# A one-core Perceiver layer: new instruction orders on all engines, and the self-attention bias as an fp32 product with the identity

## The diff under test

The bias is added by VectorE in the middle of the masking, is kept in fp32, and enters each projection as a product of the identity with it; GpSimd's split is gone. GpSimd's constants (owner, qk) come ahead of its first power. VectorE makes the picks after the first masked tile, copies the second bank of values, and makes two of the four selections after the second norm's last statistics. ScalarE copies the folded weight first and the projection's weight earlier. TensorE makes the bias and the projection's weight earlier, transposes the next tile ahead of a projection and adds the next bias after it, and the turned selections come between the residuals, without warming products. The softmax of the self-attention goes in parts of 3 + 1 queries instead of 2 + 2.

```diff
-    WQKV_BANK = 5
-    BQKV_BANK = 6
+    WQKV_BANK = 7
+    BQKV_BANK = 3
-    TURN_WARM = 1
...
 gpsimd
-            pool.wait_ge(s["small_in"], 16)
-            g.tensor_copy(idx_f[:], idx_sb).then_inc(s["idx_done"], 1)
             (mask)
-            (rstd[0])
             (ident)
-            g.memset(sel_b[:], 0.0).then_inc(s["sel_zeroed"], 1)
...
-            (xbp)
-            pool.wait_ge(s["bias_done"], 1)
-            g.tensor_copy(bias_b[:], bias_all(bias_sb[:])).then_inc(s["split_done"], 1)
...
-            g.tensor_copy(bias_b[96:128], bias_left[96:128, 1]).then_inc(s["split_done"], 1)
             (owner, constants of qk)
+            (rstd[0])
+            (idx_f)
+            (xbp)
             (pick_w, gate, rstd[1], rstd[2])
 scalar
-            both(0)
             (fold_sb)
+            both(0)
             both(1)
+            values_out(0)
             probs_by_key(0)
-            values_out(0)
             both(2)
             probs_by_key(1)
-            both(3)
-            values_out(1)
-            probs_by_key(2)
             (wqkv_sb)
+            both(3)
+            probs_by_key(2)
             probs_by_key(3)
...
+                part = slice(0, 3) if i == 0 else slice(3, S)
 vector
-            (pick, picked)
             (stats of x, queryT, nrstd)
             masked(0)
+            (pick, picked)
             masked(1)
+            (bias_sb)
             masked(2)
             masked(3)
             (code, most)
             slots_taken(0)
+            dve.wait_ge(s["vp_ps"], 2)
+            v.tensor_copy(vp_sb[:, 2:S].rearrange("p s h d -> p (s h d)"), bank[VP_BANK[1]][:]).then_inc(s["vp_late"], 1)
             slots_taken(1)
-            slots_taken(2)
-            slots_taken(3)
-            (bias_sb)
...
+                if w == S:
+                    slots_taken(2)
+                    slots_taken(3)
                 if w:
                     norm_apply(1, x1[:, w - 1], w - 1)
...
-            pair = [slice(0, 2), slice(2, S)]
+            part = [slice(0, 3), slice(3, S)]
 tensor
             (scores 0, scores 1, fold)
+            (bqkv)
+            scores(2)
             (rank)
-            scores(2)
             scores(3)
+            pe.wait_ge(s["fold_done"], XH)
+            (wqkv)
             values(0), probs_turned(0), values(1), probs_turned(1), probs_out(0)
-            (wqkv, bqkv)
+            probs_turned(2)
             probs_out(1)
-            probs_turned(2)
             probs_turned(3)
             probs_out(2)
...
-                mm(bank[QKV_BANK[t]][:, 0:3 * D], sel_b[:], bias_b[:], start=True, stop=False)
+                mm(bank[QKV_BANK[t]][:, 0:3 * D], ident[:], bias_sb[:].rearrange("p a d -> p (a d)"), start=True, stop=False)
...
             transpose_1(0)
             probs_out(S - 1)
             bias_1(0)
-            project(0)
-            transpose_1(1)
-            for t in range(1, S):
-                bias_1(t)
+            for t in range(S):
+                if t < S - 1:
+                    transpose_1(t + 1)
                 project(t)
                 if t < S - 1:
-                    transpose_1(t + 1)
+                    bias_1(t + 1)
...
+            turn(0)
+            turn(1)
             pe.wait_ge(s["rows_in"], 16)
-            for t in range(S):
-                residual(t)
-            keep_warm(TURN_WARM)
+            residual(0)
+            residual(1)
+            turn(2)
+            residual(2)
+            residual(3)
             pe.wait_ge(s["gate_done"], 1)
-            for k in range(G):
-                turn(k)
-                keep_warm(TURN_WARM)
             slot_gates(0, G * S)
```

More of the change, by code:

```diff
@@ L124, in perceiver_layer @@
         bias_sb = sb("bias_sb", [128, 3, D])
-        bias_left = sb("bias_left", [128, 2, 3 * D])
-        bias_b = sb("bias_b", [128, 3 * D], BF16)
-        sel_b = sb("sel_b", [128, 128], BF16)
         warm = sb("warm", [128, 512], BF16)
@@ L194, in perceiver_layer @@
         names = """xT_in wqk_in wvp_in small_in wqc_ps wqc_done key_ps key_done query_ps query_done fold_ps nrstd_done
-        nbias_done sel_zeroed sel_done bias_done split_done left_done centre_zeroed centre_done
+        nbias_done bias_done centre_zeroed centre_done
         owner_zeroed owner_low owner_pad x_in ctx_in ws_in rows_in most_done res_done out_done acc_done
@@ L198, in perceiver_layer @@
         rstd_done idx_done mask_zeroed mask_done slot_done xbp_done tor_zeroed tor_done pick_done pickw_done
-        gate_done      qkv_done expr_done x2b_done fold_done vp_ps vp_done
+        gate_done      qkv_done expr_done x2b_done fold_done vp_ps vp_done vp_late
         score_done exp_done probT_ps probT_done wqkv_ps wqkv_done bqkv_ps bqkv_done turn_ps turn_done xnT_ps xnT_done
@@ L263, in _ @@
                             pattern=[[0, XH], [-1, B]], channel_multiplier=1).then_inc(s["mask_done"], 1)
-            pool.wait_ge(s["half_done"], 1)
-            pool.wait_ge(s["mv_done"], S)
-            g.tensor_tensor(rstd[0][:], mv[0][:, :, 1], half[:], ALU.pow).then_inc(s["rstd_done"], 1)
             g.memset(ident[:], 0.0).then_inc(s["ident_zeroed"], 1)
@@ L272, in _ @@
                             pattern=[[-1, 128]], channel_multiplier=1).then_inc(s["ident_done"], 1)
-            g.memset(sel_b[:], 0.0).then_inc(s["sel_zeroed"], 1)
[L275 to L286, removed]
-            pool.wait_ge(s["bias_done"], 1)
-            g.tensor_copy(bias_b[:], bias_all(bias_sb[:])).then_inc(s["split_done"], 1)
[L290 to L296, removed]
-            g.tensor_copy(bias_b[96:128], bias_left[96:128, 1]).then_inc(s["split_done"], 1)
-            pool.wait_ge(s["split_done"], 3)
             g.memset(owner[:], 1.0).then_inc(s["owner_zeroed"], 1)
@@ L314, in _ @@
                         g.memset(qk[:, i, j, :, HD:HD + 1], float(n) / QSCALE).then_inc(s["tor_done"], 1)
+            pool.wait_ge(s["half_done"], 1)
+            pool.wait_ge(s["mv_done"], S)
+            g.tensor_tensor(rstd[0][:], mv[0][:, :, 1], half[:], ALU.pow).then_inc(s["rstd_done"], 1)
+            pool.wait_ge(s["small_in"], 16)
+            g.tensor_copy(idx_f[:], idx_sb).then_inc(s["idx_done"], 1)
+            pool.wait_ge(s["x_in"], 16)
+            pool.wait_ge(s["rows_in"], 16)
+            g.tensor_tensor(xbp[:], x_sb[:], row_sb[:, 0, :].rearrange("p (o d) -> p o d", o=1).to_broadcast([128, S, D]),
+                            ALU.add).then_inc(s["xbp_done"], 1)
             pool.wait_ge(s["pick_done"], TOPK)
@@ L389, in _ @@
             xn_by_feature(0)
[L390 to L394, removed]
+            for t in range(S):
+                if t < S - 1:
+                    xn_by_feature(t + 1)
+                act.wait_ge(s["qkv_ps"], t + 1)
+                a.activation(qkv[:, t].rearrange("p a d -> p (a d)"), bank[QKV_BANK[t]][:, 0:3 * D], ACT.Copy)\
                     .then_inc(s["qkv_done"], 1)
@@ L400, in _ @@
                 act.wait_ge(s["scd_done"], i + 1)
-                a.activation(expd[:, 2 * i:2 * i + 2].rearrange("p q k h -> p (q k h)"),
-                             scd[:, 2 * i:2 * i + 2].rearrange("p q k h -> p (q k h)"), ACT.Exp, scale=QSCALE).then_inc(s["expd_done"], 1)
+                part = slice(0, 3) if i == 0 else slice(3, S)
+                a.activation(expd[:, part].rearrange("p q k h -> p (q k h)"), scd[:, part].rearrange("p q k h -> p (q k h)"), ACT.Exp, scale=QSCALE).then_inc(s["expd_done"], 1)
             for t in range(S):
@@ L443, in _ @@
             v.memset(warm[:], 0.0).then_inc(s["warm_done"], 1)
[L445 to L452, removed]
             dve.wait_ge(s["x_in"], 16)
@@ L486, in _ @@
             masked(0)
+            dve.wait_ge(s["idx_done"], 1)
+            dve.wait_ge(s["iota_done"], 1)
+            for j in range(TOPK):
+                v.tensor_tensor(pick[:, j], idx_f[:, :, j:j + 1].to_broadcast([128, S, E]),
+                                iota_e[:].rearrange("p (o e) -> p o e", o=1).to_broadcast([128, S, E]),
+                                ALU.is_equal).then_inc(s["pick_done"], 1)
+            dve.wait_ge(s["pick_done"], TOPK)
+            v.tensor_tensor(picked[:], pick[:, 0], pick[:, 1], ALU.max).then_inc(s["picked_done"], 1)
             masked(1)
+            dve.wait_ge(s["bqkv_ps"], 1)
+            dve.wait_ge(s["rows_in"], 16)
+            v.tensor_tensor(bias_sb[:], bank[BQKV_BANK][:, 0:3 * D].rearrange("p (a d) -> p a d", d=D), row_sb[:, 3:6],
+                            ALU.add).then_inc(s["bias_done"], 1)
             masked(2)
@@ L584, in wide @@
             def wide(ap):
-                return ap.rearrange("p q (o h) -> p q o h", o=1).to_broadcast([128, 2, S, H])
+                return ap.rearrange("p q (o h) -> p q o h", o=1).to_broadcast([128, ap.shape[1], S, H])
             def row_max(i, q):
@@ L607, in weigh_values @@
             def weigh_values(q, k0, k1):
-                dve.wait_ge(s["pn_done"], q // 2 + 1)
```

(36 more changed lines are left out.)

## The program it belongs to

```python
x = x + cross_attention(layernorm(x), ctx)          # 2 heads of 64, causal mask: of 2048 keys only the first 128 count
x = x + self_attention(layernorm(x))                # over the 4 positions, 16 heads of 8, for each batch row
x = x + moe(layernorm(x), scores, weights, indices) # 8 experts, 2 per token, 128 -> 512 -> GELU -> 128

# self_attention
xt  = xn @ w_tor.T + b_tor
qkv = xt @ in_proj_w.T + in_proj_b                  # so: xn @ W + b, with W and b folded on the chip
scores = (q * scale) @ k.T + toroidal_bias          # 0, 1 or 2 per pair of positions
out = softmax(scores) @ v @ out_w.T + out_b
```

## Baseline

| | before |
|---|---|
| three runs, us | 78.61, 80.36, 82.51 (median 80.36) |
| profiled execution: time / span, us | 78.61 / 76.4 |
| busy: PE, VectorE, ScalarE, GpSimd, us | 60.0, 36.4, 24.5, 15.6 |
| chain that ended last, by engine | PE 57%, DVE 13%, POOL 9%, DMA 5%, issue 5%, ACT 4% |
| mean granted TensorE clock | 0.941 |

### One profiled run, no edit

One profiled execution on the slowest core, in us unless ns is written; L12 is line 12 of the kernel. 1 busy time (PEld: TensorE's weight loads), 2 busy tenths in 40 slices (PEclk: granted clock), 3 DMA queues, 4 the chain that ended last, 5 costly groups with the idle time before them and its releaser, 6 DMA issues.

```text
span 76.4 us, 1152 instructions
## 1 busy us (share of the span) xinstructions
PE 60.0 (79%) x368; PEld 48.1 (63%) x368; DVE 36.4 (48%) x132; ACT 24.5 (32%) x65; POOL 15.6 (20%) x52
## 2 busy tenths in 40 slices
PE   5999559983006968599994999999999999979700
PEld 1166437662006433498993955799999999969600
DVE  1007699659008818994899676501103301151430
ACT  0614077983001054209111182173344044400000
POOL 5304781028894310000000064000000000000000
PEclk9999999999655599999999999999999999999995
DMA  0799999996000000000000000000000000000022
GB/s 9 248 372 314 261 401 424 416 414 266 6 0 0 0 0 0 0 9 0 0 0 0 0 4 0 0 0 9 0 0 0 0 0 9 0 0 0 0 80 71
DMA packets 3240, 6.33 MB, mean 83 GB/s; under 512 B 417, under 2 KB 1697, under 8 KB 3233
## 3 DMA queue, kind: packets, MB, share of 16 engines
q1 hardware_dynamic: 2800, 5.71, 20.9%
q10 hardware_dynamic: 432, 0.52, 2.0%
HBM read 5.97 MB, written 0.26 MB: 82 GB/s over the span
## 4 chain that ended last, share of the span: by engine, by line
PE 57%; DVE 13%; POOL 9%; DMA 5%; issue 5%; ACT 4%; SPq 1%; ACTq 0%; DVEq 0%; POOLq 0%
PE bank L945 12%; PE bank L932 12%; DMA small_sb<-in_small 5%; PE bank L833 5%; PE bank L957 3%; PE bank L905 3%; PE bank L748 3%; PE bank L881 3%; PE bank L711 3%; DVE pv L609 2%; PE bank L780 2%; PE bank L816 2%; PE bank L952 2%; PE bank L861 1%; POOL rstd L267 1%
## 5 line engine op out<-in xcount | busy, mean ns | idle before, releaser
L945 PE MATMUL bank<-hid,w_sb 128*128 128x168 f32 x64 | 10.5, 307 | 0.5 <-DVE yT L665 0.5
L417 ACT ACTIVATE hid<-bank 128x336 f32<-128x336 f32 x16 | 7.2, 451 | 10.7 <-PE bank L932 9.6
L932 PE MATMUL bank<-xg,w_sb 128*128 128x168 f32 x64 | 10.3, 307 | 0.2 <-issue 0.2
L945 PEld LDWEIGHTS bank<-hid,w_sb 128*128 128x128 f32 x64 | 9.4, 190 | 0.7 <-issue 0.7
L665 DVE COPY yT<-bank 128x168 f32<-128x168 f32 x8 | 2.7, 333 | 14.8 <-PE bank L945 14.8
L932 PEld LDWEIGHTS bank<-xg,w_sb 128*128 128x128 f32 x64 | 9.4, 190 | 0.4 <-issue 0.4
L801 PE MATMUL bank<-ident,xn 128*128 128x128 f32 x4 | 1.4, 348 | 5.6 <-DVE xn L532 5.6
L327 POOL TENSOR_TENSOR rstd<-mv,half 128x1 f32<-128x1 f32 x4 | 2.2, 550 | 17.5 <-DVE mv L528 17.5
L881 PE MATMUL bank<-ident,pv 128*128 128x128 f32 x32 | 4.1, 277 | 1.0 <-DVE pv L609 1.0
L347 ACT ACTIVATE prob<-nscore,nbias,nrstd 128x128 f32<-128x128 f32 x8 | 3.9, 488 | 3.1 <-DVE nbias L484 3.1
L833 PE MATMUL bank<-wqkv_sb,xnT 128*128 128x384 f32 x8 | 4.1, 604 | 0.9 <-ACT xnT L387 0.9
(11 more groups left out here) (127 smaller groups left out, 111.5 us busy)
## 6 DMA issues: line engine op xcount, KB each, us to landing
w_sb<-in_w SPq DMA_DIRECT2D x8, 512.0 KB, 10.5
row_sb<-in_rows SPq DMA_DIRECT2D x1, 384.0 KB, 6.1
ws_sb<-in_w_self SPq DMA_DIRECT2D x1, 320.0 KB, 4.7
ctx_sb<-in_ctxT SPq DMA_DIRECT2D x1, 256.0 KB, 3.3
xT_sb<-in_xT ACTq DMA_DIRECT2D x1, 256.0 KB, 4.3
x_sb<-in_x SPq DMA_DIRECT2D x1, 256.0 KB, 4.4
out<-acc SPq DMA_DIRECT2D x2, 128.0 KB, 2.6
wqk_sb<-in_w_qk ACTq DMA_DIRECT2D x1, 128.0 KB, 3.6
```

The lines of the kernel that those rows point to most:

```text
L417: a.activation(hidr[:, e % 2, 2 * c:2 * c + 2], bank[HR_BANK[e % 2][c]][:, 0:2 * WIDE].rearrange("p (c n) -> p c n", c=2), ACT.Gelu).then_ ...
L932: last = mm(bank[HR_BANK[e % 2][c // 2]][:, c % 2 * WIDE:(c % 2 + 1) * WIDE], w1_sb[:, e, c * 128:(c + 1) * 128], xg[:, e].rearrange("p t ...
L945: last = mm(bank[YT_BANK][:, 0:WIDE], w2_sb[:, e, c], hidr[:, e % 2, c], start=(c == 0), stop=(c == FC - 1))
```

## Forecast, written ahead of the run

GpSimd's queue was taken to set the path between 16 and 36 us. The terms 5.2 + 1.0 + 1.1 + 0.3 = 7.6 us, less 0.2, gave 80.36 - 7.4 = 73.0 us, range 70.4 to 75.6.

## Measured

Change in run time: -10.9%.

| | before | after |
|---|---|---|
| median of 12 executions each, us | 80.32 (78.42 to 82.51) | 70.64 (69.4 to 72.25) |
| ratio, with its 95% interval | | 0.891 (0.883 to 0.900) |
| profiled execution: time / span, us | 78.61 / 76.4 | 70.16 / 68.4 |
| mean granted clock, profiled execution | 0.941 | 0.991 |

Executions of one kernel differ mostly by how long TensorE's clock was at half (of before, a span of 80.1 us had a mean granted clock of 0.886 and one of 76.4 us 0.946), and the ratio compares the least disturbed ones while the medians hold all: the medians lie 9.7 us apart, the two profiled times 8.45.

The account below looks back on a forecast made before the run.

Parts of the forecast that it names:

- The main cause: Second norm's first 1/std: GpSimd's in-order queue sets the path; with the split gone it starts 4.4 us earlier.
- The clock that comes back with the stall: First projection, slow after TensorE's stall: with the clock kept, it and its stall give back about 1 us.
- The price of the fp32 bias: Four fp32 bias products at the projections: at most 2.2 us of TensorE, three of them in waits the old order had.
- The first stage: Up to xn(0), 5.2 us earlier: bias add (0.57 us) and two selections leave VectorE's queue ahead of the first residual.
- The exponential's wait: Behind qkv(3): turned selections no longer delay ScalarE's exponential, so VectorE's 1.1 us wait should go.
- The shorter last part of the softmax: Self-attention, 3+1 split: one query's values, not two, are left before the last sums, 0.3 us.
- The feared half clock from the projections to the sums: TensorE's clock at half there, about 7 us more, ending near 80 us; within 2%: 0.03, slower by over 2%: 0.02.
- the starting point: Whole kernel: the time before, 80.36 us, from which the predicted gain of 7.4 us was taken.

Follow-up runs that it names:

- the bias part alone: Kernel before without GpSimd's split, bias as an fp32 product with the identity, other orders kept: 76.84 us; with the first stage filled, 73.54 us.

## Looking back

### Why the prediction was right, and where it was short

It said 73.0 us, 7.4 less; measured were 70.64, 9.7 less by the medians and 8.0 by the spans of the two profiled executions.

The main cause, as predicted: GpSimd runs its queue in order, and in the kernel before the bias split and, behind it, constants and gates stood ahead of the first 1/std of the second norm. The variance was ready at 18.10 us, the 1/std began at 22.58. In the changed kernel the wait is 0.07 us. Taking only the split away, with TensorE's first stage filled with products that nobody reads so that its clock stays, gives 73.54 us against 78.81 with the same filling alone: 5.27 us. Between the profiled executions of these two kernels 4.83 us are gained behind the variance, of which 4.41 are this wait, and 0.73 are lost ahead of it. Moving only constants and gates ahead of the split, in the kernel before, gave 2.3 us behind the variance.

What the prediction did not see: the split did not have to go. Put back into the changed kernel it is finished at 16.2 us, ahead of the variance, because VectorE adds the bias at 10.3 us there (11.2 in the changed kernel) and not at 16.1, and because constants and gates are done ahead of it. Place in the queue was the matter; the split's removal cures it, and so does an earlier bias. The second cure took 72.33 us, 1.7 more than the changed kernel, of which 0.5 lie outside the span. What it lost behind the variance was clock: with its bias product issued four times the clock held in the profile, and the time from the variance to the end was 51.7 us instead of 53.0, the changed kernel's being 51.4.

The clock that comes back with the stall, predicted as 1.0 us: the stretch from variance to the first products of self-attention fell from 10.76 to 5.64 us, 5.12, of which 0.07 instead of 4.48 us of waiting explains 4.41; 0.71 is left for the clock, net of the longer fp32 bias products. Keeping the clock in the old stall with products that nobody reads shortened the same stretch by 1.33 us, with the bf16 bias.

The price of the fp32 bias, predicted to hide: right for the pace. From one projection to the next it is 1.42 us in the trace (19.86 to 21.28) against 1.45. The bias products do stand on the chain, 0.65 us each, where TensorE had waited for the next transposed tile before. The kernel with the bias part alone reaches the first products 5.61 us after the variance, the changed kernel 5.64; so the changed order of transposes and biases adds nothing by itself.

The first stage, predicted 0.8 us earlier (5.2 for the first normalized tile less 4.4): the variance comes 1.08 us earlier. That the sizes agree is in part luck. The prediction took it from VectorE's queue, where the bias add (0.57 us) and two selections leave their place ahead of the first residual. But in the kernel before VectorE also stood still ahead of that add, with the selections done, while the first weighted values were ready at 14.68 us:

```profile
14.00 0.68 PE L780 MATMUL bank<-vp_sb,probT 128*128 128x128 f32 x4
...
16.14 0.56 DVE L504 TENSOR_TENSOR bias_sb<-bank,row_sb 128x384 f32<-128x384 f32 x1 [1.43 <-PE bank L792]
```

By these rows moving the add was worth more than its 0.57 us, and taking out the two selections next to nothing. Two more things were not counted: with the picks moved back the first scores start at 7.51 us instead of 8.23, and GpSimd's addition for the cross-attention's bias now holds VectorE up by 1.0 us on the chain, at 8.9 us.

The exponential's wait, predicted 1.1: the stretch to the first sum of exponentials fell by 1.07. The shorter last part of the softmax, predicted 0.3: the next stretch fell by 0.55.

The feared half clock from the projections to the sums did not come: the changed kernel's profile shows full clock up to the output. In six of its twelve executions the mean is 0.968 to 0.975, so in these the clock was at half for a while, in a place that no trace shows.

The term that was mis-sized is the starting point. A sum read from one profile was taken off the median, 80.36, as if every execution lost what the profile showed. The profiled execution was among the fastest (78.61). Others lose more clock, and that in the thin first stage: products that nobody reads, put there, left the span of the profiled execution as it was (76.2 against 76.4) but took 1.24 us off the median (80.05 to 78.81), the highest execution falling from 82.23 to 79.97. The changed kernel has real work there, two products of 384 columns moved into it, and an earlier first score. That this is what steadies its median is an argument; no run undid these two moves alone. In numbers: the two profiled spans lie 8.0 us apart. The median lies 1.71 us above the profiled time before and 0.48 after, which makes 1.23, near the 1.24 of the filling. The last 0.45 lies outside the span (78.61 - 76.4 = 2.21 before, 70.16 - 68.4 = 1.76 after). All kernels that make the split have 2.1 to 2.3 us there; without it the changed kernel has 1.7 to 1.9, the bias part alone 1.8 with the filling but 2.7 to 3.1 without. Its cause stays open.

Left open too: the bias part alone, without filling, has a median span 2.3 us longer than with it (74.0 against 71.7), where the same filling took 1.2 off the kernel before, though TensorE's order there is the same. In its profile TensorE stood 1.59 us ahead of the first scores (0.76 in the kernel before) and the clock was at half from 10.3 to 17.1 us; what set that off no run shows.

The Trainium skill, "TensorE: Matmul & The Clock Gate", advises in its table "Why this matters for your kernels" against long idle gaps of TensorE between bursts of products, which bring half clock back. The trace of the stall agrees: 0.50 granted at 20 us, after TensorE's last product at 17.9, and 1.00 in the changed kernel, whose longest gap from 5 to 25 us is 0.90 us (9.71 to 10.61). In the two shorter gaps below the length alone does not decide. With the split put back into the changed kernel the clock fell at 18.3 us, in the first of them; in the kernel with the bias part alone and the first stage filled it stayed at 1.00 through the second:

```profile
18.51 0.48 PE L807 MATMUL bank<-ident,xn 128*128 128x128 f32 x1 [1.42 <-DVE xn L529]
```

```profile
20.19 0.33 PE L785 MATMUL bank<-ident,xn 128*128 128x128 f32 x1 [1.41 <-DVE xn L508]
```

### What to carry to other kernels

Where an engine waits for one small result, look at what stands ahead of that result's instruction on the other engine's in-order queue, and move it into that queue's earlier waits; ask whether its input can be made earlier before rewriting what it computes. A lengthened product costs nothing in pace while it fits into a wait of its engine. Moving one engine's work earlier can make it meet another's: here GpSimd's addition met VectorE's first scaling. Before a sum from one profile is taken off a median, see where the profiled execution lies among the times.

### What the runs showed of the hardware

VectorE stood still while GpSimd ran an elementwise operation on two tiles. The changed kernel's timeline:

```profile
8.84 1.27 POOL L288 TENSOR_TENSOR xbp<-x_sb,row_sb 128x512 f32<-128x512 f32 x1 [0.49 <-DMA row_sb<-in_rows]
8.91 1.22 DVE L449 TENSOR_SCALAR nbias<-nmax,rstd 128x2 f32<-128x2 f32 x1
...
11.03 0.23 DVE L449 TENSOR_SCALAR nbias<-nmax,rstd 128x2 f32<-128x2 f32 x1
...
13.48 0.51 DVE L430 TENSOR_TENSOR take<-slot_no,code 128x336 f32<-128x336 bf16 x1
```

And with the split put back:

```profile
12.84 0.92 POOL L311 TENSOR_TENSOR bias_left<-bias_sb,bias_b 64x384 f32<-64x384 f32 x1
12.89 1.22 DVE L454 TENSOR_TENSOR take<-slot_no,code 128x336 f32<-128x336 bf16 x1
```

The same two-column scaling takes 0.23 us alone and 1.22 when it begins 0.07 us behind GpSimd's addition; it ends as that ends (10.13 and 10.11 us). A selection takes 0.51 us alone and 1.22 behind a subtraction of the split. So the split is not free for VectorE even where GpSimd has time for it, and the changed kernel still loses 1 us in its first stage to the addition of the cross-attention's bias; with the bias part alone it met the first scaling in the same way (1.19 us). The Trainium skill, "SBUF — State Buffer", section "Who interferes with whom", says that a VectorE instruction with two inputs in SBUF contends with a GpSimd instruction that reads SBUF and that the later one blocks for the whole of the other; these rows agree for the selection. For the scaling it names the two-port modes, which no run here tells apart.

An fp32 product of 384 columns costs four bf16 ones: 0.65 us on the chain of the changed kernel, against 0.16 for one bf16 product on the chain of the kernel that issued it four times, both at full clock.
